# A graph layer's segment sum: six one-hot buffers, columns turned a stage earlier, 107 gathered units

### What does this kernel compute?

```python
h = x @ node_w.T
rf = edge_attr @ review_w.T
m = (h[src] + rf) * edge_weight
y = x + segment_sum(m, dst, num_segments=12500)
out = (y - mean(y)) / sqrt(var(y) + 1e-5)        # over the 64 features
```

### Which lines change?

Units go from 116 to 107, groups from 71 to 79 (1413 tiles counted), and the loop's steps take one or two units in another pattern. Six buffers hold the one-hot matrices, and the next group's first six are made ahead, during `sum_x`. `cols`, `slot_rel` and `hot_rel` have two buffers; the columns of the next group are turned after 12 tiles of this one, in the bank of `x_sums_ps`. The four tiles that share a quarter of a unit's partitions are now summed into one block of 32 columns, at offsets of 8 (which the wider, otherwise zero `unit_hot` gives), so that a unit has one block of 128 columns instead of four: one copy of 128 columns, one slot matrix of 128 and one window product instead of four. The batches' turns stay in the middle of `sum_x`. The core of the diff:

```diff
-HOT_BUFS = 3
+HOT_BUFS = 6
 W_HIGH = -(1 << 12)
 SPAN = 7
 UT = 16
 SLOTS = 4
 BATCH = 4
 CYCLE = 16
-UNITS = 116
-STEPS = (2, 1, 2, 1, 2, 2, 1, 2, 1, 2)
+UNITS = 107
+STEPS = (1, 1, 2, 1, 1, 2, 1, 1, 2, 1, 1, 2)
+TAIL_STEPS = (2, 1, 1, 1, 1, 1)
 LATE_UNITS = 4
 PAD = 32
+SUB = 8
...
+        unit_hot = [sb(f"unit_hot{b}", [P, STACK, QUADS * PAD + SUB]) for b in range(2)]
+        slot_hot = [sb(f"slot_hot{b}", [P, WIN]) for b in range(2)]
+        unit_slots = [sb(f"unit_slots{b}", [P, 2 * F]) for b in range(2)]
...
-        cols = sb("cols", [P, W0 + 1, GT])
-        slot_rel = sb("slot_rel", [NS, 1])
+        cols = [sb(f"cols{b}", [P, W0 + 1, GT]) for b in range(2)]
+        slot_rel = sb("slot_rel", [NS, 2])
         slot_no = sb("slot_no", [NS, 1])
         spread = sb("spread", [GT, NS])
         hot_key = [sb(f"hot_key{b}", [P, KEYS], F32R) for b in range(HOT_BUFS)]
         hot_lo = [sb(f"hot_lo{b}", [P, 2, P], F32R) for b in range(HOT_BUFS)]
-        hot_rel = sb("hot_rel", [P, GT, SPAN])
+        hot_rel = [sb(f"hot_rel{b}", [P, GT, SPAN]) for b in range(2)]
...
-        unit_ps = ps("unit_ps", [P, BLOCKS_U * 2 * F])
+        unit_ps = ps("unit_ps", [P, 512])
         count_ps = [ps(f"count_ps{b}", [P, 2, 512]) for b in range(2)]
         x_sums_ps = ps("x_sums_ps", [P, 512])
         attr_ps = ps("attr_ps", [P, 512])
-        turn_ps = ps("turn_ps", [P, 512])
+        window_bank = ps("window_bank", [P, 512])
         table_ps, row_ps, w_t_ps = count_ps[0][:, 0, :], count_ps[0][:, 1, :], count_ps[1][:, 1, :]
         out_ps = [count_ps[b][:, :, :].rearrange("p a (j f) -> p (a j) f", f=2 * F) for b in range(2)]
         slot_rows_ps = x_sums_ps[0:NS, P:P + 2 * F]
-        slot_window_ps = turn_ps[:, 256:256 + WIN]
-        unit_window_ps = turn_ps[:, 384:384 + WIN]
+        turn_ps = x_sums_ps[:, 2 * P:2 * P + (W0 + 1) * GT + 1]
+        slot_window_ps = window_bank[:, 256:256 + WIN]
+        unit_window_ps = window_bank[:, 384:384 + WIN]
         batch_ps = attr_ps[:, P:P + 3 * BT]
-        first_ps = attr_ps[:, P + 3 * BT:P + 3 * BT + BATCH * BLOCKS_U]
-        window_ps = unit_ps
+        first_ps = attr_ps[:, P + 3 * BT:P + 3 * BT + BATCH]
+        window_ps = unit_ps[:, 0:WIN]
...
-                hot = unit_hot[h][:, :, 0:SPAN]
-                rel, w = (rel_cols[:, unit.i // BATCH, n, k:k + UT].unsqueeze(2).to_broadcast([P, UT, SPAN])
-                          for n in range(2))
-                dve.tensor_tensor(hot, column[:, 0:SPAN].unsqueeze(1).to_broadcast([P, UT, SPAN]), rel, ALU.is_equal
-                                  ).then_inc(unit_hot_made, 1)
+                hot = unit_hot[h][:, :, 0:QUADS * PAD].rearrange("p q (j c) -> p q j c", j=QUADS)[:, :, :, 0:SPAN]
+                shape = [P, STACK, QUADS, SPAN]
+                rel, w = (rel_cols[:, unit.i // BATCH, n, k:k + UT].rearrange("p (q j) -> p q j", q=STACK)
+                          .unsqueeze(3).to_broadcast(shape) for n in range(2))
+                number = column[:, 0:SPAN].unsqueeze(1).unsqueeze(1).to_broadcast(shape)
+                dve.tensor_tensor(hot, number, rel, ALU.is_equal).then_inc(unit_hot_made, 1)
                 dve.wait_ge(unit_hot_made, unit.u * 2 + 1)
                 dve.tensor_tensor(hot, hot, w, ALU.mult).then_inc(unit_hot_made, 1)
 
             def make_slot_hot(unit):
 
-                k = unit.i % BATCH * BLOCKS_U
+                k = unit.i % BATCH
                 dve.wait_ge(batch_read, unit.b + 1)
                 dve.wait_ge(unit_multiplied, unit.u - 1 + BEGUN)
-                dve.tensor_tensor(slot_hot[unit.i % 2][:, :, :],
-                                  column[:, :].unsqueeze(1).to_broadcast([P, BLOCKS_U, WIN]),
-                                  slot_dst[:, unit.i // BATCH, k:k + BLOCKS_U].unsqueeze(2).to_broadcast(
-                                      [P, BLOCKS_U, WIN]), ALU.is_equal).then_inc(slot_hot_made, 1)
+                dve.tensor_scalar(slot_hot[unit.i % 2][:, :], column[:, :], slot_dst[:, unit.i // BATCH, k:k + 1],
+                                  None, ALU.is_equal).then_inc(slot_hot_made, 1)
 
             def copy_unit(unit):
 
                 dve.wait_ge(unit_summed, unit.u + 1 + BEGUN)
-                dve.tensor_copy(unit_slots[unit.i % 2][:, :], unit_ps[:, :]).then_inc(unit_copied, 1)
+                dve.tensor_copy(unit_slots[unit.i % 2][:, :], unit_ps[:, 0:2 * F]).then_inc(unit_copied, 1)
...
-            def make_hot(g, tiles):
+            def make_hot(g, odd, tiles):
 
                 n0 = tiles_before(g)
                 for t in tiles:
                     h = t % HOT_BUFS
 
-                    if t >= HOT_BUFS:
+
+                    if isinstance(g, int) and g == 1 and t < HOT_BUFS:
+                        dve.wait_ge(counted, n0)
+                    elif t >= HOT_BUFS or not (isinstance(g, int) and g == 0):
                         dve.wait_ge(counted, n0 + t - HOT_BUFS + 1)
-                    dve.tensor_scalar(hot_key[h][:, :], count16[:, :], cols[:, KEY, t:t + 1], None, ALU.is_equal)
+                    dve.tensor_scalar(hot_key[h][:, :], count16[:, :], cols[odd][:, KEY, t:t + 1], None, ALU.is_equal)
...
-            def begin_hot(g):
+            def begin_hot(g, odd):
 
 
                 dve.wait_ge(cols_ready, g + 1)
-                n0, nt = tiles_before(g), tiles_of(g)
-
-                if not (isinstance(g, int) and g == 0):
-                    dve.wait_ge(counted, n0)
-                rel = hot_rel[:, 0:nt, :]
...
                 def step_of(at, ahead):
 
                     g, units = at.g, at.units
+                    odd, half = at.odd, HOT_BUFS // 2
+                    if not (isinstance(g, int) and g == GROUPS - 1):
+                        prepare(g + 1)
                     make_slot_hot(units[0])
-                    make_hot(g, range(HOT_BUFS, 2 * HOT_BUFS))
+                    make_hot(g, odd, range(2 * half, 3 * half))
                     for unit in units[1:]:
                         make_unit_hot(unit)
-                    make_hot(g, range(2 * HOT_BUFS, 3 * HOT_BUFS))
+                    make_hot(g, odd, range(3 * half, 4 * half))
                     for unit in units[1:]:
                         make_slot_hot(unit)
-                    make_hot(g, range(3 * HOT_BUFS, 4 * HOT_BUFS))
+                    make_hot(g, odd, range(4 * half, 5 * half))
                     add_unit(units[0], at.added)
-                    make_hot(g, range(4 * HOT_BUFS, GT))
+                    make_hot(g, odd, range(5 * half, GT))
                     for unit in units[1:]:
                         add_unit(unit, at.added + 1)
                     for unit in ahead:
...
                     if at.batch:
                         prepare_batch(at.batch)
                     add_slots(g - 1, at.added + len(units))
-                    make_slots_hot(g)
+                    make_slots_hot(g, odd)
                     if not (isinstance(g, int) and g == GROUPS - 1):
-                        prepare(g + 1)
+                        begin_hot(g + 1, 1 - odd)
                         if at.batch:
                             take_src(at.batch)
-                        begin_hot(g + 1)
-
-                def run_steps(r, after):
-
-                    steps_ = list(round_steps(r))
+                        make_hot(g + 1, 1 - odd, range(half, HOT_BUFS))
...
                     read_slots(g - 1)
-                    read_counts(g, range(0, 2 * HOT_BUFS))
+                    read_counts(g, range(0, HOT_BUFS))
                     for unit in units[1:]:
                         copy_unit(unit)
+                    read_counts(g, range(HOT_BUFS, 2 * HOT_BUFS))
+                    if not (isinstance(g, int) and g == GROUPS - 1):
+                        read_cols(g + 1, 1 - at.odd)
+                        if not (isinstance(g, int) and g == GROUPS - 2):
+                            load_rows(g + 2)
                     read_counts(g, range(2 * HOT_BUFS, GT))
                     read_attr(g)
                     if not (isinstance(g, int) and g == GROUPS - 1):
                         load_attr(g + 1)
                         if at.batch:
                             read_batch(at.batch)
-                        read_cols(g + 1)
-                        if not (isinstance(g, int) and g == GROUPS - 2):
-                            load_rows(g + 2)
                     read_x_sums(g)
...
-                for b in range(BLOCKS_U):
+                hot = unit_hot[h][:, :, :].rearrange("p q c -> p (q c)")
+                for q in range(STACK):
                     for j in range(QUADS):
-                        t = b * QUADS + j
-                        done = pe.matmul(unit_ps[j * PAD:(j + 1) * PAD, b * 2 * F:(b + 1) * 2 * F],
-                                         unit_hot[h][:, t, :], rows[:, s, t, :], start=True, stop=True)
+                        at = (q * QUADS + j) * PAD
```

(72 more changed lines are left out.)

98 lines of the change are left out of this document (54 added, 44 removed).

### What does the profiler show before the change?

The page is one execution under the profiler, slowest core; times in us unless marked ns, Lnnn a source line. Parts: engine busy times, 40 slices in busy tenths (PEclk is TensorE's granted clock), DMA queues, the critical chain, the costliest instruction groups (busy, mean ns, idle before and its releaser), DMA issues.

```text
span 2617.5 us, 69646 instructions
## 1 busy us (share of the span) xinstructions
PE 2317.9 (89%) x26306; PEld 2128.4 (81%) x26307; DVE 1591.5 (61%) x4134; ACT 1179.1 (45%) x1951; POOL 2027.2 (77%) x1885
## 2 busy tenths in 40 slices
PE   2999999989989989899899899898997997998984
PEld 1888888878878878888788788788887887887884
DVE  6666665655666556556466566565665664665654
ACT  1544444534544444444344444354444443444533
POOL 7777777777777777777777777777777777777775
PEclk9999999999989999999999899999998998998987
DMA  7333333333333333333233333333233332332322
GB/s 137 71 71 77 71 72 64 69 69 65 71 67 69 68 69 70 63 68 69 61 69 68 71 70 67 63 70 72 60 69 69 70 70 61 69 69 58 67 51 67
DMA packets 491766, 181.15 MB, mean 69 GB/s; under 512 B 449029, under 2 KB 461508, under 8 KB 491206
## 3 DMA queue, kind: packets, MB, share of 16 engines
q1 hardware_dynamic: 259490, 68.52, 12.3%
q0 software_dynamic: 59392, 60.94, 12.0%
q10 hardware_dynamic: 172510, 46.74, 8.3%
HBM read 172.85 MB, written 3.20 MB: 67 GB/s over the span
## 4 chain that ended last, share of the span: by engine, by line
POOL 75%; issue 21%; PE 2%; DMA 0%; POOLq 0%; ACT 0%; DVE 0%; SPq 0%; DVEq 0%; ACTq 0%
POOL rows L492 75%; PE x_sums_ps L1259 1%; PE count_ps L1234 1%; DMA rows<-x,src_cols 0%; PE unit_ps L1165 0%; PE turn_ps L1176 0%; ACT counts L1047 0%; PE count_ps L1288 0%; POOLq L487 0%; POOLq L489 0%; DMA stage_w<-edge_weight 0%; PE attr_ps L1226 0%; ACT L1012 0%; SPq L402 0%; POOLq L561 0%
## 5 line engine op out<-in xcount | busy, mean ns | idle before, releaser
L492 POOL DMA_INDIRECT rows<-x,src_cols x1856 | 2017.7, 1087 | 570.4 <-issue 564.9
L1047 ACT ACTIVATE counts<-count_ps 128x686 f32<-128x686 f32 x1269 | 985.3, 802 | 288.1 <-PE count_ps L1234 276.3
L1234 PE MATMUL count_ps<-hot_key,hot_lo 128*128 128x344 f32 x5076 | 1071.0, 347 | 32.8 <-DVE hot_lo L746 0.2
L745 DVE TENSOR_SCALAR hot_key<-count,cols 128x687 fp32r<-128x687 f16 x1269 | 744.2, 586 | 487.5 <-PE count_ps L1234 485.7
L1234 PEld LDWEIGHTS count_ps<-hot_key,hot_lo 128*128 128x128 f32 x5076 | 819.6, 196 | 143.0 <-issue 59.9
L1259 PE MATMUL x_sums_ps<-counts,x_tab 128*64 128x126 f32 (+1 forms) x13916 | 788.5, 271 | 48.7 <-ACT counts L1047 47.8
L1259 PEld LDWEIGHTS x_sums_ps<-counts,x_tab 128*64 128x64 f32 x13916 | 755.0, 137 | 64.5 <-ACT counts L1047 60.1
L746 DVE SCALAR_TENSOR_TENSOR hot_lo<-count,cols 128x256 fp32r<-128x256 f16 x1269 | 606.5, 478 | 0.0
L1165 PE MATMUL unit_ps<-rows,unit_hot 128*32 128x128 f32 x3712 | 141.5, 299 | 150.8 <-DMA rows<-x,src_cols 128.7
L1165 PEld LDWEIGHTS unit_ps<-rows,unit_hot 128*32 128x32 f32 x3712 | 107.1, 118 | 170.0 <-issue 165.5
L1226 PEld LDWEIGHTS attr_ps<-hot_rel,g_attr 128*128 128x128 f32 x1270 | 221.7, 199 | 14.8 <-issue 11.4
(11 more groups left out here) (134 smaller groups left out, 923.2 us busy)
## 6 DMA issues: line engine op xcount, KB each, us to landing
rows<-edge_attr SPq DMA_DIRECT2D x116, 512.0 KB
g_attr<-edge_attr ACTq DMA_DIRECT2D x70, 576.0 KB
rows<-x,src_cols POOLq DMA_INDIRECT x1856
out<-x_tab SPq DMA_DIRECT2D x10, 256.0 KB
g_idx<-src ACTq DMA_DIRECT2D x70, 9.0 KB
g_idx<-dst ACTq DMA_DIRECT2D x70, 9.0 KB
g_w<-edge_weight ACTq DMA_DIRECT2D x70, 9.0 KB
stage<-src SPq DMA_DIRECT2D x29, 32.0 KB
```

Of the source, the lines that this page charges most:

```text
L492: pool.indirect_dma_start(out=rows[:, s, t, 0:F], out_offset=None, in_=x, in_offset=bass.IndirectOffsetOnAxis(ap=src_cols[:, c, k:k + 1].b ...
L745: dve.tensor_scalar(hot_key[h][:, :], count16[:, :], cols[:, KEY, t:t + 1], None, ALU.is_equal)
L1047: act.activation(counts[:, :, t * SPAN:(t + 1) * SPAN].rearrange("p (a h) d -> p a h d", a=2), count_ps[t % 2][:, :, 0:HALF].rearrange("p ...
L1234: last = pe.matmul(count_ps[b][:, a, 0:EVEN], hot_lo[h][:, i, :], hot_key[h][:, a * HALF:a * HALF + EVEN], start=(i == 0), stop=(i == 1))
```

### How fast was the old version?

| what | value |
|---|---|
| time, median of 3 runs | 2630.48 us (2626.24 to 2634.91) |
| time of the profiled execution | 2619.33 us |
| its span | 2617.5 us |
| TensorE, granted clock over the span | 0.959 |
| busy PE / DVE / ACT / POOL | 2317.9 / 1591.5 / 1179.1 / 2027.2 us |
| start of the first unit's sums on TensorE | 75.82 us |
| start of the products with the weights | 2554.76 us |
| TensorE's idle time before the last gathered rows | 16.77 us |
| chain that ended last | POOL 75%, issue 21%, PE 2% |

### What was predicted before the run?

TensorE was to become the bound, by a little: 2309 us of steps, 35 us of second units, 20 us of batches' turns, 76 us of start and 46 us of end make 2486 us; predicted 2488 us, range 2440 to 2540.

### Faster or slower?

Run time stayed within half a per cent, down by 0.37%.

The changed kernel takes 2618.82 us (median of 11 runs, 2615.35 to 2624.87) beside 2629.9 us for the kernel before (median of 11 runs): a ratio of 0.9963, interval 0.9953 to 0.9974. The change is faster by 0.4%, 11 us, where 5.4% was forecast, and the time lies above the range. The profiled execution took 2615.35 us and has a span of 2613.6 us.

The account below looks back on a forecast made before the run.

Parts of the forecast that it names:

- TensorE becomes the bound: Whole kernel: eight added groups make TensorE the bound, by a little, over GpSimd's stream of about 2420 us.
- The step: Loop: a one-unit step falls from 31.24 us to 29.6 us; 78 steps make 2309 us.
- VectorE with only three matrices ahead paces it: Counting in a step, 1.79 us for two tiles: VectorE paces it; six matrices ahead save 0.8 us over 18 tiles.
- The short window product: In a step, a unit's window product (eight instructions, 1.05 us) shrinks to a quarter, 0.8 us less.
- The early turn: In a step, turning the columns earlier moves work from the products with x into the counting, about even.
- Batches and second units: Loop: some 20 us for the batches' turns; 25 second units at about 1.4 us each, 35 us.
- The start: Before the loop: 76 us, as before.
- The end: After the loop: 63 us less the 17 us wait for the last gathers, 46 us.
- GpSimd's stream: GpSimd's gathers: 144 fewer at 1.39 us each shrink the stream by 200 us, to about 2420 us.
- The rival of the prediction: Counting: ScalarE's reads pace it, steps stay 31.24 us; sum 2614 us, 2657 us with waits for rows; slower had 0.03.

### Why was the prediction wrong?

That TensorE becomes the bound was forecast rightly; what paces the counting was not, nor were nearly all the sizes. The prediction's sum was 2486 us: 76 us of start, 2364 us of loop, 46 us of end. The profiled span was 2613.6 us: 99.0, 2456.2 and 58.4 us. The kernel took 2618.8 us, ratio 0.9963.

**The main cause of the small gain.** The change took GpSimd off the path and put TensorE on it at almost the same time. Eight more groups of 18 tiles cost TensorE eight more steps of at least 30.4 us, 243 us, which uses up what was free before: with 116 units on the new code TensorE waited 199 us for gathered rows, and behind such waits it ran at a lower granted clock (0.94 over the span, 0.992 with 107 units). The two kernels with the new code show it: with 107 units 2618.8 us, chain 82% TensorE, no wait for gathered rows; with 116 units put back 2618.3 us, chain 76% GpSimd. Both bounds stand at the same time, so the split gave nothing. They stand so close because the new split also made the start 23 us later (below): with that start mended, the kernel with 107 units took 2586.6 us, 32 us less than the one with 116. The prediction had said that TensorE becomes the bound, and that held; it had TensorE 92 us too fast in the loop.

**The step.** It was forecast at 29.6 us with one unit and measured at 30.43 us; 78 times 0.83 us are 65 us. The step of the prediction that failed is "VectorE with only three matrices ahead paces it", with the 0.8 us that six ahead were to save. Two tiles take 1.79 us before and after, with six matrices ready too, and with VectorE held to three ahead a one-unit step still took 30.44 us (that kernel took 2697.6 us, but by its two-unit steps: its changed queue made a second unit's one-hot late; with the queue's old order they took 31.80 us). With only ScalarE's copy of each count matrix halved, two tiles took 1.53 us and the step 27.93 us. The counting went at the pace of copy and product in turn on two PSUM buffers. VectorE's own 0.89 us for a matrix makes 1.78 us for two, a second bound that lay at the same place by chance, and I took the equality for a cause: lifting that bound alone changed nothing. It shows by itself where the copy is halved and VectorE is again three ahead with the columns turned late: two tiles 1.77 us, the step 29.40 us.

**The short window product** was priced at 0.8 us; with lead and early turn undone, the new layout of a unit with its one window product gave 0.56 us in a one-unit step. The product itself fell by 0.67 us (1.05 to 0.38). Before, the two tiles behind the long product ran in 1.51 us, and behind the short one they take 1.65 us (TensorE's timelines, before and after):

```profile
1341.42 1.51 PE L1234 MATMUL count_ps<-hot_key,hot_lo 128*128 128x344 f32 x8
...
1368.66 1.65 PE L1243 MATMUL count_ps<-hot_key,hot_lo 128*128 128x344 f32 x8
```

I read this as both PSUM buffers having been read during the long product, so that a part of it was hidden.

**The early turn** of the columns was called even. With lead and early turn undone together the kernel took 2625.0 us, ratio 1.0003 to the kernel before, beside 0.9963: they are worth 0.25 us in a one-unit step and about 0.4% together; what each gives alone is open. The turn now costs a wait of 0.47 us for ScalarE in the counting, and frees the products with x.

**Batches and second units** were put at 20 us in all and at 1.4 us each. By the means of the steps (30.43 us with one unit, 32.07 with a batch's turns, 32.19 with two units) a batch costs 1.6 us and a second unit 1.8 us, some 28 us more than forecast; these make the rest of the 92 us.

**The start** was taken "as before", and came 23 us later. With 107 units the table of their `dst` is one load of 107 rows of 8 KB. From 20 to 40 us the DMA engines were 0.35 busy where they had been 0.89, and VectorE waited 34.5 us for the load instead of 11.3. With that load issued as 96 and 11 rows, and nothing else changed, the first unit's sums started at 63.9 us instead of 99.0 and the time fell to 2586.6 us, ratio 0.9845. This side effect of the number 107, 23 us, cost more than the whole change brought, 11 us. The Trainium skill, page "DMA: Bandwidth & Descriptors", section "Why a DMA increments its semaphore by 16 and not by 1", says that a transfer is spread over the largest number of engines up to 16 that divides the slowest dimension of both sides. By that rule, an estimate from the counts of rows, 107 rows go through one engine, 116 through four, 96 through sixteen; the three starts (99.0, 75.8 and 63.9 us) agree with it in order, and the DMA engines' busy share from 20 to 40 us too (0.35, 0.89 and 1.16).

**The end** was put at 46 us: 63 us less a wait of 17. The 63 us rested on a misread start of the products with the weights (2554.76 us for 2544.32), and left out what lies between the last products with x and these. From the last products with x the end had been 77.3 us, and less the wait it is 60 us, where 58.4 was measured.

**GpSimd's stream** was to shrink by 144 x 1.39 = 200 us; its busy and issue time fell by 89 us (2582.6 to 2493.5), since the mean gather rose from 1087 to 1141 ns. In the timelines 18 gathers of 2 us or more stood over their 0.945 us by 47 us before, and 65 by 143 us after. This did not set the end here. It would have been next: where ScalarE copied only half of each count matrix, the mean gather was 1286 ns and the kernel took 2762 us, though TensorE's steps were 2.5 us shorter.

The rival of the prediction, that ScalarE's reads pace the counting, was right in its cause and wrong in its price: its step of 31.24 us had kept the long window product, and its third of the waits for rows did not stay. That its sum without the waits, 2614 us, meets the measured span is luck: a step 0.81 us too long (63 us) made up for the start (23 us), the batches and second units (28 us) and the end (12 us).

### What carries over to other kernels?

Before work is shifted from one engine to another, both bounds are to be worked out for the new split, with the measured length of a step that waits for nothing; here they crossed so close that two splits gave the same time until the start was mended. That two engines show the same period does not tell which one paces the loop, and it may be both: the first pairs after a full lead tell it, or a run with one side's work cut. And a new count of rows has to be looked at wherever it becomes the shape of a transfer.

### What did the runs show of the hardware that was not expected?

A load of 856 KB to 107 partitions held the start for 35 us longer than the same bytes as 96 and 11 partitions.

GpSimd's indirect DMA, 0.94 us alone, took up to 6.18 us when it was issued inside an unbroken run of VectorE's one-hot work (fp16 in, fp32r out), and the kernels' means lay between 1087 and 1316 ns. In the timelines of all eight kernels each of the 598 gathers of 2 us or more starts inside such a run, and 571 of them end 0.8 to 1.0 us after a run has ended, as if their own 0.94 us began only there. The gathers that meet no one-hot work took 0.95 to 0.97 us in the mean and never over 1.46 us. Not each gather in a run is held, and the length of the runs alone does not order the means: VectorE spent 732 us in runs of 4 us or more in the changed kernel (1141 ns) and 711 us in the one with the half copy (1286 ns). The Trainium skill, page "GPSIMD Engine Reference", section "Key points", has GpSimd share its SBUF interfaces with VectorE, with contention for instructions in a 2-port mode or with two SBUF inputs; the rows agree that there is contention, and do not show by which of the two.

After a wait of 7.66 us for gathered rows the kernel before ran a stretch at a granted clock of 0.53, near the lower of the two levels, 1.2 of 2.4 GHz, and the sums of a unit took 1.94 us in it instead of 1.08. First the row of TensorE's timeline, then two stretches with their length, the busy us of PE, PEld, DVE, ACT and POOL, the granted clock (third from the end), DMA share and GB/s:

```profile
1305.83 1.94 PE L1165 MATMUL unit_ps<-rows,unit_hot 128*32 128x128 f32 x32 [7.66 <-DMA rows<-x,src_cols]
...
1305.80:1310.00 4.20, 4.17 (x41) 3.81 (x42) 0.32 (x1) 0.92 (x2) 3.29 (x4) 0.53 0.29 63
1310.00:1320.00 10.00, 9.80 (x61) 8.69 (x60) 9.09 (x24) 8.02 (x11) 7.87 (x8) 1.00 0.29 61
```

The kernel after has no waits for gathered rows, and its clock over the span is 0.992.
